# The fourth chunk's scans of a fused two-layer decoder are carried into the next turn's head

## The chip, the cores and the metric

The kernel runs on one core of a Trainium2 chip. The metric is the device time of one execution in microseconds (us). PE is the matmul engine, PEld its weight load, DVE the vector engine, ACT the scalar (activation) engine, POOL the engine GpSimd, SP the engine that issues most DMAs. The engines run their own instruction lists in order and meet at semaphores.

## The reference

Input `x` is 32 sequences of 256 tokens with 256 features; a context of 120 rows belongs to each sequence. Two layers, each sublayer with a residual and a LayerNorm behind it:

```python
x = ln(x + random_feature_product(x))            # norm 1: exp features, 256 x 256
x = ln(x + cross_attention(x, ctx))              # norm 2: 16 heads of 16, 120 keys
for _ in range(3):                               # norm 3: three coupling cycles
    tf = sigmoid(mlp4(out)); out = out + coupling(tf, global) * twist(out)
x = ln(x + mamba(x))                             # norm 4
x = ln(x + (gelu_tanh(x @ ctx.T) * (x @ ctx.T)) @ ctx)   # norm 5
x = ln(x + gate * expert[argmax(router(x))](x))  # norm 6: 8 experts, top 1
```

The costly part is `mamba`: `xr = x @ W_in.T` has 1024 columns, half of them convolved along time (4 taps) and put through silu to give `xc`, half put through silu to give `res`. With `delta = softplus(xc)`, each of 512 channels has 16 states, `h[t] = exp(-delta[t] * a) * h[t-1] + xc[t]**2`, and the output is `(xc * sum_states(h) * silu(res) + D * xc) @ W_out.T`.

## The kernel before

The 32 sequences go through in 16 groups of 2 (512 tokens). The engines run a software pipeline of turns. In one turn, group `f` does norm 1's transposes, attention, norm 2 and the coupling cycles; group `m`, one behind, does mamba; group `b`, two behind, norms 4 and 5 and the routing; group `e`, three behind, the experts on a sorted tile; and group `nxt`, one ahead, starts its features. Twelve middle turns are one hardware loop; there are three turns ahead of it and three behind, and after them a tail over 20 sorted tiles. Each engine's order in a turn is written out by hand in its own `turn` or `turn_` function.

Mamba has 512 channels = 4 chunks of 128 partitions, 16 states each, so 64 scans of 128x512. For scan k = 16 c + n: ACT computes the decay `exp(delta * a)` into slot k % 12 of `a_ring` (`decays`, L1679); DVE scans with it and the square of `xc`, which lies in PSUM bank 3 (`xc2`, written at L1674), into slot k % 6 of `h_ring` (L1247); POOL adds the 16 results of a chunk into `ysum` (L1900) and multiplies by `res` (L1905); DVE adds `D * xc` (the `out` step, L1253), and PE multiplies by `W_out` into banks 6 and 7 (`mamba_out`), on top of the residual. `PLAN` is the order of the 64 scans and 4 outs; `states(m, n)` runs it up to step n, and between such calls DVE does the other groups' work. A ring slot makes an engine wait: decay k for scan k - 12, scan k for add k - 6.

Before the change all 68 steps of `m` lie in one turn. I call the stretch from the turn's last scan to the next turn's first scan the head, and the stretch of scans the body. In the head DVE does rotations 4 and 5 (the third coupling cycle, L1200 to L1203), the last out, norm 3 (L479, L486, L504), norm 1's apply, norm 4's sums (L1275, with the four `mamba_out` chunks in PSUM) and apply (L1286), the convolution for the new `m` (`convolve`, L1224 and L1226, in two halves of two chunks) and 16 maxima of scores for attention (L1159), for which PE alternates scores with `mamba_in` (the product with `W_in`). ACT does softplus, and POOL then `deltas` (L1867). The body begins when the maxima are done. In the body lie norm 5, the routing (`route`, `weigh_expert`, `find_places`, `plan_turn`), `normalize_context` (L1182), norm 2, the rotations of cycles 1 and 2, `values`, `sorted_add` and norms 6 and 1 of other groups. ACT's body has softmax (L1578, 16 slots in pairs), decays between, the coupling cycles (`cycle`, L1611 to L1630) and table loads (L1531, L1643, L1685, L1699). POOL ends a turn with 4 indirect DMAs of `scatter` (L1875) and 4 of `store` (L1885).

## Time and profile before

| | |
|---|---|
| median of 3 runs | 3086.72 us (3083.65 to 3094.2) |
| profiled execution | 3088.2 us, span of its instructions 3086.4 us |
| busy over the span | PE 72%, PEld 46%, DVE 78%, ACT 58%, POOL 53% |
| instructions | DVE 4002, ACT 3206, POOL 1303, PE 10524 |
| DMA | 95.94 MB, mean 31 GB/s |
| mean granted PE clock | 0.806 of full |

An engine's busy share says how full it is on average, and not which wait ends last. The views that follow therefore look at one turn: the waits of the fullest engine, and the order of its instructions. In a timeline the first number is the start in us from the span's start, the second the duration, xN how many like instructions are merged, and the bracket the engine's idle time before it, with what released it.

### The profile page before, as it was taken

Reading aid. Unit: us, or ns where it says so; the run is one execution under the profiler, and the core shown is the slowest. Engines: PE = TensorE matmul, PEld = TensorE weight load, DVE = VectorE, ACT = ScalarE, POOL = GpSimd, SP = SyncE. Lnnn points to the kernel's source line nnn. Section 1 sums busy time; section 2 is a strip of 40 time slices with the busy share of each in tenths; the row PEclk is TensorE's granted clock in tenths of the full one; section 3 lists DMA queues with packets and bytes.
Section 4 is the critical chain, followed back from the end, with each engine's and each line's share of the span. In section 5 each row is a group of like instructions: output and inputs, shape, how many; then the busy total and the mean of one; then the engine's idle time right before and its main releaser. Section 6 shows DMA issues by size and latency. Waiting matters only on the chain. (4 is left out here: it accounts for less than half of the span.)

```text
span 3086.4 us, 40850 instructions
## 1 busy us (share of the span) xinstructions
PE 2232.2 (72%) x10524; PEld 1426.8 (46%) x10524; DVE 2403.0 (78%) x4002; ACT 1790.4 (58%) x3206; POOL 1631.1 (53%) x1303
## 2 busy tenths in 40 slices
PE   6886877868686786868688686868868686865334
PEld 3544544544544454444445344444545444543223
DVE  2268878798888888888888888788888888888933
ACT  1557575646666574666657465665756566575511
POOL 1046465555645555564555566455655645465832
PEclk7867978888888888788788878878887887987567
DMA  3000010010010101001010100101010010101024
GB/s 112 11 8 10 14 31 21 17 44 14 3 53 10 47 17 49 13 10 48 10 55 10 49 13 14 44 10 55 10 49 13 19 39 0 48 1 48 0 69 152
DMA packets 45401, 95.94 MB, mean 31 GB/s; under 512 B 7773, under 2 KB 23327, under 8 KB 44960
## 3 DMA queue, kind: packets, MB, share of 16 engines
q1 hardware_dynamic: 38304, 77.27, 8.0%
q0 software_dynamic: 6912, 16.93, 1.5%
q14 instruction: 158, 1.29, 0.1%
q8 instruction: 27, 0.44, 0.1%
HBM read 76.72 MB, written 20.60 MB: 32 GB/s over the span
## 5 line engine op out<-in xcount | busy, mean ns | idle before, releaser
L1900 POOL TENSOR_TENSOR ysum<-ysum,h_ring 128x512 f32<-128x512 f32 x896 | 1153.4, 1287 | 576.8 <-DVE h_ring L1247 511.6
L1247 DVE TENSOR_TENSOR_SCAN h_ring<-a_ring,bank 128x512 f32<-128x512 f32 x1024 | 1170.5, 1198 | 68.7 <-ACT bank L1674 60.8
L1679 ACT ACTIVATE a_ring<-soft,decay 128x510 f32<-128x510 f32 x1024 | 665.3, 713 | 137.2 <-DVE h_ring L1247 136.3
L682 PE MATMUL bank<-spare,w_cn_w 128*128 128x256 f32 x768 | 261.1, 488 | 324.8 <-ACT spare L1611 316.3
L682 PEld LDWEIGHTS bank<-spare,w_cn_w 128*128 128x128 f32 x768 | 164.7, 238 | 408.6 <-ACT spare L1611 329.4
L1867 POOL TENSOR_TENSOR soft<-xc,soft 128x512 f32<-128x512 f32 x64 | 80.9, 1274 | 453.1 <-ACT soft L1657 453.1
L682 PE MATMUL bank<-x3T,w_winT 128*128 128x512 f32 x512 | 272.9, 666 | 32.4 <-ACT x3T L518 24.1
L1159 DVE TENSOR_REDUCE smax<-bank 128x4 f32<-128x480 f32 x256 | 156.4, 653 | 133.2 <-PE bank L682 133.1
L497 ACT ACTIVATE ln_logv<-ln_mv,eps 128x4 f32<-128x4 f32 x100 | 29.6, 296 | 378.8 <-DVE ln_mv L490 320.6
L682 PE MATMUL bank<-qT,kmask 32*120 32x256 f32 x1024 | 213.1, 509 | 46.8 <-ACT spare L1578 37.7
L682 PE MATMUL bank<-x12T,w_cn_w 128*128 128x256 f32 x768 | 209.1, 428 | 26.0 <-ACT x12T L1564 15.3
L1900 POOL TENSOR_TENSOR ysum<-h_ring 128x512 f32<-128x512 f32 x64 | 81.8, 1277 | 250.8 <-DVE h_ring L1247 250.5
L682 PEld LDWEIGHTS bank<-x12T,w_cn_w 128*128 128x128 f32 x768 | 160.4, 214 | 61.9 <-ACT x12T L1564 21.5
L1578 ACT ACTIVATE spare<-bank 120x512 f32<-120x512 f32 x256 | 138.3, 593 | 86.5 <-PE bank L682 86.2
L682 PE MATMUL bank<-kmask,qT 32*128 32x240 f32 x1024 | 148.6, 410 | 46.2 <-DVE smax L1159 45.4
L682 PEld LDWEIGHTS bank<-x3T,w_winT 128*128 128x128 f32 x512 | 98.4, 208 | 146.6 <-issue 100.7
L682 PE MATMUL bank<-w_woutT,xpad 128*128 128x256 f32 x512 | 142.6, 440 | 29.7 <-DVE xpad L1253 29.7
L682 PEld LDWEIGHTS bank<-kmask,qT 32*128 32x128 f32 x1024 | 92.8, 194 | 129.2 <-DVE smax L1159 80.2
L682 PEld LDWEIGHTS bank<-qT,kmask 32*120 32x120 f32 x1024 | 96.8, 229 | 108.8 <-ACT spare L1578 71.8
L1200 DVE TENSOR_TENSOR qT<-couple,x12T 128x256 f32<-128x256 f32 x96 | 59.3, 618 | 109.5 <-ACT couple L1630 109.5
L682 PEld LDWEIGHTS bank<-w_woutT,xpad 128*128 128x128 f32 x512 | 114.0, 227 | 56.8 <-DVE xpad L1253 30.8
L682 PE MATMUL bank<-w_wo,qT 128*128 128x256 f32 x256 | 87.2, 515 | 70.4 <-DVE qT L1182 70.4
(238 smaller groups left out, 4254.1 us busy)
## 6 DMA issues: line engine op xcount, KB each, us to landing
sorted_weights<-in_expert_w SPq DMA_DIRECT2D x64, 384.0 KB, 3.9
sorted_rows<-sorted_x SPq DMA_DIRECT2D x64, 130.0 KB, 2.4
x0T<-in_xT SPq DMA_DIRECT2D x16, 512.0 KB, 3.3
x<-in_x SPq DMA_DIRECT2D x16, 512.0 KB, 3.3
ctxT<-in_ctxT SPq DMA_DIRECT2D x16, 240.0 KB, 2.5
ctxTb<-in_ctxT SPq DMA_DIRECT2D x16, 240.0 KB, 2.7
ctxb<-in_ctx SPq DMA_DIRECT2D x16, 240.0 KB, 3.2
a_ring<-in_expert_w SPq DMA_DIRECT2D x8, 384.0 KB, 3.8
```

Source lines behind the costliest of these rows:

```text
L497: a.activation(n.logv[:, :], n.mv[:, :, 1], ACT.Ln, bias=eps[:, :]).then_inc(n.log_ready.sem, 1)
L682: return pe.matmul(o, l, r, start=start, stop=stop)
L1159: v.tensor_reduce(smax[:, t, :].rearrange("p (e r h) -> p r e h", e=DC, r=4)[:, r, :, :], bank[u % 3][:, 0:480].rearrange("p (e h k) -> p ...
L1200: cyc_chain.then(v.tensor_tensor(out=turn[:, 0, b, :], in0=couple[:, b, :], in1=z1, op=ALU.mult))
L1247: scanned.then(v.tensor_tensor_scan(h_ring[:, k % HRING, :], a_ring[:, k % RING, :, :].rearrange("p b s -> p (b s)"), xc2, 0.0, ALU.mult, ...
L1578: a.activation(probs[:, s % 4, :, :].rearrange("p k s -> p (k s)"), bank[s % 3][0:KEYS, :], ACT.Exp, scale=1.0 / np.sqrt(DK)).then_inc(pro ...
L1679: a.activation(a_ring[:, k % RING, :, 1:S], delta[:, c, :].rearrange("p (b s) -> p b s", b=NB)[:, :, 1:S], ACT.Exp, scale=decay[:, k:k + 1 ...
L1867: p.tensor_tensor(out=delta[:, c, :], in0=xc[:, c, :], in1=soft[:, c, :], op=ALU.add)\
L1900: p.tensor_tensor(out=total, in0=first, in1=h_ring[:, k % HRING, :], op=ALU.add)\
```

## The change

The plan's 68 steps are cut at step 52. In its own turn, `m` now runs chunks 0 to 2 (48 scans, outs 0 and 1), then scans 0 and 1 of chunk 3. The other 14 scans of chunk 3 and outs 2 and 3 run in the next turn's head (`carried(b, ...)`), between the convolution and the maxima; `len(PLAN)` is reached after the maxima, and only then the new `m` starts its scans. POOL's `add_chunk` for chunk 3 opens the next turn, with the new group's first two `deltas` after its ninth add; `add_bias` and `norms` go behind adds 5 and 9 of the new chunk 0; `scatter` and `store` now follow chunk 2. ACT does the last 8 decays of `b` in the head, copies chunk 3 of `xc` and `res` into `spare` at the turn's end (`keep`), and does norm 4's rstd and copy, and the gelu of the gated product, between the softmax pairs. PE's third and fourth `mamba_out` chunks and norm 4's transposes go behind the scores; `mamba_in` uses banks 4 and 5 alone. Norm 4 on DVE comes after the new group's first 3 scans, its apply after 5, the gated product after 9, norm 5 after 11 and 13, and the routing correspondingly later; `normalize_context(f, 1)` goes ahead of `plan_turn`. Rings grow to 13 and 8 slots, `ysum` to 3; `dynamic_dma_scratch_size` is set to 8192 bytes. ACT's decays stand ready up to 45, 50 and 56 around cycles 2 and 3, where they stood at 48 and 64.

```diff
-RING = 12
-HRING = 6
+RING = 13
+HRING = 8
-SQUARE_AT = (0, 18, 36, 59)
+SQUARE_AT = (6, 18, 36, 50)
+YSUM = (0, 1, 2, 1)
...
+CARRIED = IC - 1
+HALF = AFTER["scan", CARRIED - 1, STATES - 1]
...
+                carried(b, HALF + 8)
+                if m is not None:
+                    convolve(m, b, 0)
+                carried(b, HALF + 10)
+                if f is not None:
+                    maxima(f, 0, 1)
+                carried(b, HALF + 12)
+                if f is not None:
+                    maxima(f, 1, 2)
+                if m is not None:
+                    convolve(m, b, 2)
+                if f is not None:
+                    maxima(f, 2, 4)
+                carried(b, HALF + 14)
+                if f is not None:
+                    maxima(f, 4, 6)
+                carried(b, HALF + 16)
+                if f is not None:
+                    maxima(f, 6, 8)
+                    negate_maxima(f)
+                carried(b, len(PLAN) - 1)
+                if f is not None:
+                    copy_maxima(f)
+                carried(b, len(PLAN))
+                states(m, b, 3)
                 if b is not None:
                     ln4_sum(b)
...
+                states(m, b, 5)
+                if b is not None:
                     ln4_apply(b)
+                states(m, b, 9)
                 if b is not None:
                     gated(b)
+                states(m, b, 11)
                 if b is not None:
                     ln5_sum(b)
+                states(m, b, 13)
                 if b is not None:
                     norm_apply(v, n5, b)
...
+                states(m, b, HALF)
                 if f is not None:
                     rotate(f, 4)
                     rotate(f, 5)
-                states(m, len(PLAN))
-                if f is not None:
                     ln3_sum(f)
                 if nxt is not None:
                     norm_apply(v, n1, nxt)
+                states(m, b, HALF + 2)
...
@@ (ACT)
-            def softmax(g, s0, s1):
+            def softmax(g, b, s0, s1):
...
+                    elif s == 0 and b is not None:
+                        a.wait_ge(scanned.sem, scanned.at(b, len(PLAN)))
...
+            def keep(g):
+
+                a.copy(xc3, xc[:, CARRIED, :]).then_inc(kept_ready.sem, 1)
+                a.copy(res3, res[:, CARRIED, :]).then_inc(kept_ready.sem, 1)
...
+                if f is not None:
+                    softmax(f, b, 0, 2)
+                if b is not None:
+                    norm_rstd(a, n4, b)
+                decays(m, b, 10)
+                if f is not None:
+                    softmax(f, b, 2, 4)
+                if b is not None:
+                    norm_copy(a, n4, b, MB)
+                decays(m, b, 12)
                 if b is not None:
                     gated(b)
+                    nat()
+                if f is not None:
+                    softmax(f, b, 4, 6)
@@ (POOL)
+                if b is not None:
+                    add_chunk(b, None, CARRIED, in_head)
+                elif m is not None:
+                    deltas(m, 0, 2)
                 if m is not None:
+                    for c in range(CARRIED):
+                        add_chunk(m, b, c, in_turn)
@@ (PE, in the attention loop)
+                        if k == 1:
+                            mamba_out(b, None, None, 3, 4)
+                        elif k == 3:
+                            pe.wait_ge(n4.x_ready.sem, n4.x_ready.at(b, NT))
+                            norm_turn(pe, n4, b, MB)
+                        elif k == 4:
+                            gated_in(b)
+                        elif k == 6:
                             gated_out(b)
-                        elif k == 7:
+                        elif k == 9:
                             norm_turn(pe, n5, b, MB)
-                        elif k == 9:
+                        elif k == 11:
                             router(b)
...
-    nc = bacc.Bacc("TRN2", target_bir_lowering=False, num_devices=1)
+    nc = bacc.Bacc("TRN2", target_bir_lowering=False, num_devices=1, dynamic_dma_scratch_size=8192)
```

## Rows read from the trace of the kernel before

**Rows 1.** Windows view: length, busy and count per engine, clock, DMA.

```profile
712.30:2677.00 1964.70, 1486.04 (x7141) 948.62 (x7140) 1643.10 (x2674) 1221.22 (x2190) 1105.57 (x877) 0.83 0.09 27
2094.70:2143.60 48.90, 40.64 (x162) 22.97 (x161) 36.98 (x75) 22.19 (x37) 21.03 (x18) 0.90 0.23 76
2143.60:2271.70 128.10, 94.20 (x494) 63.20 (x493) 111.97 (x171) 88.81 (x162) 79.90 (x63) 0.81 0.03 10
2830.80:2943.20 112.40, 33.22 (x101) 22.99 (x101) 96.67 (x124) 55.12 (x89) 82.96 (x65) 0.60 0.02 5
```

**Rows 2.** Groups of DVE instructions, 712.3 to 2677.0: busy, mean ns, idle before.

```profile
L1247 DVE TENSOR_TENSOR_SCAN h_ring<-a_ring,bank 128x512 f32<-128x512 f32 x704 | 805.9, 1199 | 49.8 <-ACT bank L1674 46.2 <-issue 2.9
L1253 DVE SCALAR_TENSOR_TENSOR xpad<-ysum,w_columns,xc 128x512 f32<-128x512 f32 x44 | 39.7, 902 | 0.0
```

**Rows 3.** Waits of DVE, the same stretch: us in total, times, longest.

```profile
DVE smax L1159 <- PE bank L682: 80.2, 70, 1.7
DVE qT L1200 <- ACT couple L1630: 55.9, 11, 6.1
DVE h_ring L1247 <- ACT bank L1674: 46.2, 33, 2.8
DVE ln_stats L1275 <- issue: 33.0, 20, 2.4
DVE x L479 <- PE bank L682: 31.3, 22, 2.3
DVE x45rows L479 <- PE bank L682: 28.7, 22, 2.2
```

**Rows 4.** Timeline of DVE in one head, 2094 to 2146.

```profile
2094.58 1.42 DVE L1200 TENSOR_TENSOR qT<-couple,x12T 128x256 f32<-128x256 f32 x1
...
2100.13 0.41 DVE L1200 TENSOR_TENSOR qT<-couple,x12T 128x256 f32<-128x256 f32 x1
...
2111.93 1.09 DVE L1275 BATCH_NORM_STATS2 ln_stats<-bank 128x6 f32<-128x256 f32 x3 [2.42 <-issue]
...
2116.76 4.06 DVE L1226 SCALAR_TENSOR_TENSOR soft<-xpad,w_columns,soft 128x512 f32<-128x512 f32 x6
...
2123.77 1.22 DVE L1159 TENSOR_REDUCE smax<-bank 128x4 f32<-128x480 f32 x2 [1.70 <-PE bank L682]
```

**Rows 5.** Timeline of POOL in the same head.

```profile
2093.11 5.42 POOL L1900 TENSOR_TENSOR ysum<-ysum,h_ring 128x512 f32<-128x512 f32 x4
...
2105.38 0.97 POOL L1885 DMA_INDIRECT out<-x,sorted_rows  x1 [0.30 <-issue]
...
2131.16 2.49 POOL L1867 TENSOR_TENSOR soft<-xc,soft 128x512 f32<-128x512 f32 x2 [20.96 <-ACT soft L1657]
```

**Rows 6.** Timeline of PE, head and start of the body.

```profile
2102.64 3.62 PE L682 MATMUL bank<-w_woutT,xpad 128*128 128x256 f32 x8
...
2120.75 1.98 PE L682 MATMUL bank<-x3T,w_winT 128*128 128x512 f32 x4
...
2150.30 3.56 PE L682 MATMUL bank<-ctxb,ug 120*128 120x256 f32 x8
```

**Rows 7.** Timeline of ACT, head and body.

```profile
2132.99 3.76 ACT L1679 ACTIVATE a_ring<-soft,decay 128x510 f32<-128x510 f32 x6
...
2156.46 0.30 ACT L497 ACTIVATE ln_logv<-ln_mv,eps 128x4 f32<-128x4 f32 x1 [3.60 <-DVE ln_mv L490]
...
2204.96 1.28 ACT L1699 ACT_TABLE_LOAD   x1
```

**Rows 8.** Timeline of DVE in the body that follows.

```profile
2197.40 1.62 DVE L504 TENSOR_SCALAR x<-x,ln_mv,ln_rstd 128x256 f32<-128x256 f32 x4 [0.92 <-ACT ln_rstd L499]
2198.95 8.99 DVE L1247 TENSOR_TENSOR_SCAN h_ring<-a_ring,bank 128x512 f32<-128x512 f32 x8
2212.90 0.42 DVE L1200 TENSOR_TENSOR qT<-couple,x12T 128x256 f32<-128x256 f32 x1 [4.96 <-ACT couple L1630]
```

**Rows 9.** Timeline of POOL and DVE at the end of the last mamba turn.

```profile
2923.34 19.79 POOL L1900 TENSOR_TENSOR ysum<-ysum,h_ring 128x512 f32<-128x512 f32 x14 [1.68 <-DVE h_ring L1247]
...
2951.67 1.90 DVE L1286 TENSOR_SCALAR x45rows<-bank,ln_mv,ln_rstd 128x256 f32<-128x256 f32 x4 [1.25 <-DMA sorted_x<-x45rows,slot]
```

More of the change, by code:

```diff
@@ L531, in program @@
         TAIL_OUT = [[bank[0], bank[1]], [bank[2], bank[3]]]
-        IN = [bank[k][:, :] for k in (4, 5, 4, 5, 4, 5, 7, 4)]
+        IN = [bank[k][:, :] for k in (4, 5, 4, 5, 4, 5, 4, 5)]
         def added_after(s):
@@ L971, in turn @@
                     rotate_back(m, 1)
-                if b is not None:
-                    mamba_out(b, None, None, IC - 1, IC)
                 if f is not None:
@@ L1215, in convolve @@
                 v.wait_ge(in_read.sem, in_read.at(g, c0 + 2))
+                if c0 and b is not None:
+                    v.wait_ge(decay_ready.sem, decay_ready.at(b, STEPS))
                 for k in range(TAPS):
@@ L1235, in convolve, with step @@
                     conv_chain.end()
-            def step(g, what, c, n):
+            def step(g, past, what, c, n):
                 k = c * STATES + n
@@ L1264, in states, with carried @@
                 while scanned.n < upto:
-                    step(g, *PLAN[scanned.n])
+                    step(g, past, *PLAN[scanned.n])
+            def carried(g, upto):
+                if g is None:
+                    return
+                if scanned.n is None:
+                    scanned.start(v, g)
+                    scanned.n = HALF + 2
+                while scanned.n < upto:
+                    step(g, None, *PLAN[scanned.n])
                 if upto == len(PLAN):
@@ L1723, in turn_ @@
                     mamba_in(m, 2, IC)
-                if b is not None:
-                    norm_copy(a, n4, b, MB)
+                decays(b, None, STEPS)
+                decays_done[0] = 0
                 if m is not None:
@@ L1760, in turn_ @@
                 if f is not None:
-                    softmax(f, 10, 12)
-                if b is not None:
-                    route(b)
-                decays(m, 18)
+                    softmax(f, b, 10, 12)
+                decays(m, b, 18)
                 if m is not None:
@@ L1795, in turn_ @@
                     keys(nxt)
-                decays(m, 48)
+                decays(m, b, 45)
                 if f is not None:
@@ L1805, in turn_ @@
                     nat()
+                decays(m, b, 56)
                 if nxt is not None:
@@ L1809, in turn_ @@
                     norm_rstd(a, n3, f)
+                if m is not None:
+                    keep(m)
             setup()
@@ L1888, in store @@
                                          bounds_check=B * S - 1, oob_is_err=False).then_inc(k.stored.sem, 16)
-            def add_states(g):
-                for c in range(IC):
-                    total = ysum[:, c % 2, :]
-                    for n in range(1, STATES):
-                        k = c * STATES + n
-                        p.wait_ge(scanned.sem, scanned.at(g, AFTER["scan", c, n]))
-                        if n > 1:
-                            p.wait_ge(summed.sem, summed.at(g, c * ADDS + n - 1))
-                        first = h_ring[:, (k - 1) % HRING, :] if n == 1 else total
-                        p.tensor_tensor(out=total, in0=first, in1=h_ring[:, k % HRING, :], op=ALU.add)\
-                            .then_inc(summed.sem, 1)
-                        if k in DELTA_AFTER:
-                            deltas(g, DELTA_AFTER[k], DELTA_AFTER[k] + 1)
-                    p.wait_ge(summed.sem, summed.at(g, (c + 1) * ADDS))
-                    p.tensor_tensor(out=total, in0=total, in1=res[:, c, :], op=ALU.mult).then_inc(scaled.sem, 1)
@@ L1907, in turn_, with add_chunk @@
-            def turn_(f, m, b, nxt, e):
-                if m is not None:
-                    deltas(m, 0, 2)
-                if f is not None:
-                    add_bias(f)
-                if nxt is not None:
-                    norms(nxt)
-                if m is not None:
-                    add_states(m)
+            def add_chunk(g, past, c, between):
+                total = ysum[:, YSUM[c], :]
+                for n in range(1, STATES):
+                    p.wait_ge(scanned.sem, scanned.at(g, AFTER["scan", c, n]))
+                    if n > 1:
+                        p.wait_ge(summed.sem, summed.at(g, c * ADDS + n - 1))
+                    elif c == 1 and past is not None:
+                        p.wait_ge(n4.sub_ready.sem, n4.sub_ready.at(past, 2))
+                    first = h_ring[:, (c * STATES + n - 1) % HRING, :] if n == 1 else total
+                    p.tensor_tensor(out=total, in0=first, in1=h_ring[:, (c * STATES + n) % HRING, :], op=ALU.add)\
+                        .then_inc(summed.sem, 1)
+                    between(c, n)
+                if c == CARRIED:
+                    p.wait_ge(kept_ready.sem, kept_ready.at(g, 2))
+                p.wait_ge(summed.sem, summed.at(g, (c + 1) * ADDS))
+                p.tensor_tensor(out=total, in0=total, in1=held_c(res, c, res3), op=ALU.mult).then_inc(scaled.sem, 1)
@@ new lines, in turn_, with in_head, in_turn @@
+            def turn_(f, m, b, nxt, e):
+                def in_head(c, n):
+                    if n == DELTAS_AT and m is not None:
+                        deltas(m, 0, 2)
+                def in_turn(c, n):
+                    k = c * STATES + n
+                    if k in DELTA_AFTER:
+                        deltas(m, DELTA_AFTER[k], DELTA_AFTER[k] + 1)
+                    elif k == BIAS_AFTER and f is not None:
+                        add_bias(f)
+                    elif k == NORMS_AFTER and nxt is not None:
+                        norms(nxt)
+                if b is not None:
+                    add_chunk(b, None, CARRIED, in_head)
+                elif m is not None:
+                    deltas(m, 0, 2)
+                if m is not None:
+                    for c in range(CARRIED):
+                        add_chunk(m, b, c, in_turn)
+                else:
+                    if f is not None:
+                        add_bias(f)
+                    if nxt is not None:
+                        norms(nxt)
```

175 lines of the change are left out of this document (77 added, 98 removed).

## The prediction

> **What bounds the kernel now.** The windows view over eleven middle turns [rows 1] comes first: 1964.70 us, so a turn is 178.6 us; that it holds eleven is seen from 704 = 11 x 64 scans [rows 2]. DVE is busy 1643.1 us, 149.4 per turn, more than any other engine (ACT 111, POOL 101), and idle 29.2. DVE's in-order list sets the end: a turn is its busy time plus its waits. The waits [rows 3] say where the 29.2 are: 7.3 per turn in the maxima (80.2 / 11), 5.1 ahead of the first rotation, 4.2 at scans that wait for the square, 3.0 at norm 4's statistics, 2.8 at norm 2's sum, 2.6 at norm 5's sum; the rest is in pieces below 1 us. The one turn that I follow is split by its windows [rows 1] into a head of 48.9 us and a body of 128.1, together 177.0. The change moves DVE work and adds none, so it can win at most those 29.2 us of waits, and anything that makes DVE instructions longer comes off.
>
> The third coupling cycle, which the change is to close up, costs DVE nothing today: no wait ahead of rotation 4, where the row has no bracket [rows 4]. What may be won lies in the head's gaps.
>
> **The head, step by step.** Time 0 is the end of the last scan of chunk 2. A scan has a pitch of 1.12 us (8.99 for 8 [rows 8]), a POOL add 1.355 (5.42 for 4 [rows 5]), a decay 0.63 (3.76 for 6 [rows 7]), and eight POOL DMA issues 10.2 (0.97 + 0.30 each [rows 5]).
> - Rotations 4 and 5: four of the eight instructions take 1.4 beside POOL's adds where the others take 0.41 [rows 4]. Here POOL is nearly caught up, as the last run is 5 scans and not 11, so I take 5.4 instead of 7.0. Norm 3's sums follow without the out between, and the second half waits some 0.6 for its transposes. With norm 1's apply, two scans and norm 3's apply: 14.1.
> - POOL's last adds and product end at 3.7, its DMA issues at 13.9; only then it adds chunk 3.
> - Transposes, copies and two `mamba_in` take 5.8 more, to 19.9. DVE fills this with five scans and out 2, to 20.8. So the gap at norm 4 is gone, and the convolution starts without a wait.
> - First half of the convolution: 4.9 (4.06 for 6 plus the two scalar ones) [rows 4], plus 1.3 for two instructions beside POOL adds: 27.0. Two scans, two maxima, two scans, two maxima: 33.9. Second half 4.9 plus 1.9, because POOL's `deltas` and add 10 now run beside its end: 40.7. In the old head POOL was idle for 20.96 us there [rows 5], and all twelve ran at 0.68.
> - ACT's chain in the same time: 4 decays, two q copies, 4 decays (to 30.5), two tables, two silu, softplus (to 36.6), six decays (to 41.2), table, two silu, then the first `res`. That frees bank 4 at 44.2, and PE's seventh `mamba_in` (1.98 [rows 6]) and scores follow to 48.3. DVE, with four maxima, two scans and two maxima, is there at 47.1: a gap of 1.2, and two of 0.6 between PE and the maxima, 2.4 in all where there were 7.3. I count 3.5.
> - Last maxima 54.8, negation 55.7, scan (3,15) to 56.8, copy. Then out 3 waits for POOL: one add and one product, 2.7 us behind the scan, less the 0.4 of the copy, a new gap of 2.4. First scan of the new group at 60.2.
>
> Without its 16 scans (18.0) and out 2 (0.9) the head is 41.3, against 48.9.
>
> **The body.** Norm 4's work, about 3.8 us of DVE, now lies here. PE needs up to 3.6 for the fourth `mamba_out` [rows 6], hidden by three scans; two scans hide rstd. The gated product waits 0.5 (transposes, copies, product, table, gelu: 10.4 to 14.5, against the four scans' end at 14.0). Norm 5's sum then waits for `gated_out`, which now stands behind the weighing that needs slot 4 of softmax: 2.5, up to 3.6 at the slow speed of [rows 6] (3.56 for eight). Scan 14 waits 0.7 for its decay, because ACT waits again for norm 5's variance as it did for 3.60 [rows 7]; the routing waits 1.4; scan (1,0) waits 1.4 for the square, which stands behind two softplus and a softmax pair. To pay for it, norm 2's 2.8 goes: the second `normalize_context` is ahead of `plan_turn`, whose 4.4 us cover the projection. Norm 2's apply ends at 60.3 after the first scan, against 55.4 in the old turn. From there the chain to rotation 0 is the old one, 13.9 (transposes, copy, six decays, table 1.28 [rows 7], first cycle; 2198.95 to 2212.90 [rows 8]); eight scans hide 9.0, so the wait of 5 stays. After it: 2.3 for the square of chunk 2, 1.1 ahead of rotation 2, and chunks 1 and 2 to the end at 113.5. Cycle 3 is ready at about 109, not late.
>
> Turn: 60.2 + 113.5 = 173.7. The same kind of walk over the old turn, from first scan to norm 2's apply, gives 54.9 against 55.4, about 1% short, so I add 1.6: **175.3 against 178.6, 3.3 us less per turn.** As a ledger: waits of 29.2 become about 23, port encounters in the convolution add 3.2, the rotations give back 1.6.
>
> Costed at nothing: `keep` (two ACT copies of 0.6, while ACT waits for norm 3 for 12 us), POOL's `add_bias` and `norms` behind adds (POOL is 56% busy, and 8 slots of `h_ring` let DVE run ahead), the two more slots, and the smaller DMA scratch. For the last no row has a price; from both sides it is 0 and, if an issue had to wait for the one before to land, 1.3 us for each of 8 issues per turn, on POOL, with chunk 3's first add behind them. I take 0, nearest to the pitch of 1.27 [rows 5].
>
> **The sum.** Fourteen intervals from first scan to first scan win 3.3: -46. The last mamba turn is POOL's: 14 adds take 19.79 [rows 9], a pitch of 1.41, and its 112.40 us [rows 1] get longer by the 10.2 of DMA issues that now stand between chunks 2 and 3, and by some 5 for norms 4 and 5, which attention no longer covers; norm 4 at the end no longer waits for scatter (1.25, with the statistics' earlier start about 3) [rows 9], and the last head wins 4. Together +8. Profiled execution: 3088.2 - 46 + 8 = 3050; it is 1.5 above the median, so 3049 in the median.
>
> **A rule beside it.** The rotations' 1.4 us against 0.41, with POOL's pitch unchanged at 1.355 [rows 4, 5], show that a DVE instruction with two SBUF inputs waits for POOL's, and POOL loses nothing. The Trainium skill ("SBUF — State Buffer", Who interferes with whom) says that such an instruction contends with a GpSimd instruction that reads SBUF, and that whoever comes first holds the shared pair for the whole instruction. On DVE's side the trace agrees (1.42 against 0.41); that POOL gives way in turn is not seen in [rows 5]. By the rule this change is dangerous, as it puts POOL's adds beside twelve such instructions, and the sum would be that of the first rival below, 3120.
>
> **Rivals.**
> - *The convolution meets POOL (slower).* The out step, of the same form as the twelve, averages 0.90 beside POOL [rows 2] and would take up to 1.4, one POOL pitch. With all sixteen of the convolution at 1.4, 12 us are added per turn, not 3.2. For it: chunk 3's adds have nowhere to be but the head. Against it: POOL stops at its ninth add for softplus. It turns the sign where over 6.5 us are lost, that is at nine of sixteen. With eleven of sixteen, 8.2 us: +1.7 per turn, 3088 + 24 + 8 = 3120.
> - *Norm 4's chain in the body.* Four trips DVE, ACT, PE, ACT, DVE now stand in softmax's list; each wait on one delays the softmax pair behind it. For it: the 3.60 of [rows 7]; against it: two to four scans stand between the links. With 3 us more of waits per turn the gain is gone: 3085 to 3100.
> - *The scans fill nearly every gap.* If maxima, norm 5 and the square no longer wait, 13 us of idle time are left with 151 busy: 164, or 14 x -14.6 + 8: 2892. Halfway: 2970. Against it: the gap at rotation 0 and out 3 cannot close.
> - *It doesn't do what it says:* cycle 3 closes up, but its rotations had no wait; this is inside my forecast.
>
> **How the numbers follow.** My forecast 0.52 (3015 to 3080), norm 4's chain 0.23, the convolution's ports 0.15, gaps filled 0.10. A difference below 0.3% (9 us) can't be told from none. Faster: 0.50 of the first, 0.03 of the second, 0.10: 0.63. Same: 0.02 and 0.10: 0.12. Slower: 0.25. The range leaves out the far ends of the ports and of the filled gaps: 2995 to 3105.
>
> **What would show it.** Right: about 175 us per 64 scans, maxima waits near 3.5 per turn, a gap of some 2.4 at L1253 released by L1905, L1226 above 0.8 us on average with DVE busy near 151 per turn, x45rows L479 waiting 2.5 or more, x L479 hardly, and L1200 still waiting 5. Wrong: a mean of L1226 above 1.1 (ports), new waits of DVE on ug, logit and the square beyond 6 us per turn (norm 4's chain), or idle time below 18.

## The result and the profile after

The changed kernel takes **3193.5 us** in the median of four runs (3188.6 to 3201.7), the one before 3086.1 beside it: ratio 1.035 (1.0327 to 1.0374). I forecast 3049, a gain, with 3105 as the upper end. It is a loss of 107 us, beyond every rival that I priced. The profiled execution has a span of 3199.9 us, 113.5 more than before.

The windows view of the changed kernel (columns as in [rows 1]): eleven middle turns, then one head from the end of scan 15 of chunk 2, the 118 us of the body behind it, and the first 50 us of that body.

```profile
732.50:2763.40 2030.90, 1580.41 (x7139) 985.86 (x7139) 1627.23 (x2674) 1237.31 (x2223) 1100.54 (x880) 0.79 0.08 27
2144.20:2210.50 66.30, 44.42 (x152) 22.31 (x152) 53.15 (x80) 34.24 (x56) 34.78 (x29) 0.74 0.18 56
2210.50:2328.50 118.00, 99.81 (x497) 67.45 (x497) 94.85 (x165) 78.21 (x147) 65.30 (x52) 0.81 0.04 11
2210.50:2260.50 50.00, 43.76 (x274) 26.30 (x274) 35.59 (x59) 27.66 (x50) 30.42 (x24) 0.64 0.03 10
```

A turn is 2030.90 / 11 = 184.6 us, against 178.6 in [rows 1] and 175.3 forecast. DVE does the same work in 147.9 us (149.4 before) and idles 36.7 (29.2 before, some 23 in the forecast's ledger). So in sum DVE has no more to do, and the loss is waiting. Head and body are both longer than my walk had them: 66.3 for 60.2, and 118.0 for 113.5.

The equal sum hides one thing that did become slower. Norm 3's apply, whose instructions take 0.40 us each before, has one in every turn that takes 2.07 us, beside POOL's first add. Three instructions of the routing, 0.2 us each where they took 0.95 to 1.22, and the rotations pay it back. The two lines are of the kernel before and of the changed one:

```profile
L504 DVE TENSOR_SCALAR x<-spare,ln_mv,ln_rstd 128x256 f32<-128x256 f32 x44 | 15.1, 402 | 0.0
L520 DVE TENSOR_SCALAR x<-spare,ln_mv,ln_rstd 128x256 f32<-128x256 f32 x44 | 33.2, 814 | 0.0
```

The waits of DVE in those eleven turns (us in total, times, longest), where [rows 3] are those of before:

```profile
DVE smax L1172 <- PE bank L698: 91.8, 44, 5.4
DVE h_ring L1263 <- ACT bank L1715: 64.9, 22, 3.1
DVE qT L1213 <- ACT couple L1669: 56.1, 11, 6.0
DVE logit L1333 <- PE bank L698: 46.5, 11, 4.2
DVE ug L1316 <- ACT ug L1734: 42.8, 11, 3.9
DVE ysum L1269 <- POOL ysum L1960: 24.3, 12, 2.2
DVE x45rows L495 <- PE bank L698: 22.1, 22, 3.2
DVE soft L1239 <- ACT xpad L1676: 16.0, 11, 2.1
```

Divided by 11 and set against the forecast: maxima 8.3 for 3.5, the square 5.9 for 3.7, rotation 0 5.1 for 5, the logits 4.2 for 1.4, `ug` 3.9 for 0.5, out 3 2.0 for 2.4 (24.3 us in twelve waits), norm 5's sum 2.0 for 2.5, the convolution 1.5 for 0. The one on rotation 2 (1.1) didn't come. The differences add up to 12.8, and the 23 of the ledger with them to 35.8 of the 36.7 found; the rest is in pieces below 1 us. They fall into three places: the maxima in the head, the front of norm 5 and the routing in the body, and the square behind them.

The head and the start of the body on DVE in the timeline:

```profile
2157.35 3.02 DVE L520 TENSOR_SCALAR x<-spare,ln_mv,ln_rstd 128x256 f32<-128x256 f32 x4
...
2168.37 1.03 DVE L1239 TENSOR_SCALAR soft<-xpad,w_columns 128x512 f32<-128x512 f32 x2 [1.32 <-ACT xpad L1676]
2169.32 4.05 DVE L1241 SCALAR_TENSOR_TENSOR soft<-xpad,w_columns,soft 128x512 f32<-128x512 f32 x6
...
2191.15 1.22 DVE L1172 TENSOR_REDUCE smax<-bank 128x4 f32<-128x480 f32 x2 [0.84 <-PE bank L698]
2197.70 1.22 DVE L1172 TENSOR_REDUCE smax<-bank 128x4 f32<-128x480 f32 x2 [5.33 <-PE bank L698]
...
2209.84 0.75 DVE L1269 SCALAR_TENSOR_TENSOR ysum<-ysum,w_columns,spare 128x512 f32<-128x512 f32 x1 [2.05 <-POOL ysum L1960]
...
2228.40 0.69 DVE L1316 TENSOR_TENSOR ug<-bank,ug 120x512 f32<-120x512 f32 x1 [3.93 <-ACT ug L1734]
...
2250.09 0.19 DVE L1333 TENSOR_TENSOR logit<-bank,w_rows 128x32 f32<-128x32 f32 x1 [4.23 <-PE bank L698]
...
2254.50 3.44 DVE L1263 TENSOR_TENSOR_SCAN h_ring<-a_ring,bank 128x512 f32<-128x512 f32 x3 [3.10 <-ACT bank L1715]
```

PE in the same stretch:

```profile
2162.43 5.29 PE L698 MATMUL bank<-x3T,w_winT 128*128 128x512 f32 x8 [0.68 <-ACT x3T L534]
...
2193.04 3.63 PE L698 MATMUL bank<-x3T,w_winT 128*128 128x512 f32 x4 [1.91 <-ACT res L1679]
...
2210.64 3.78 PE L698 MATMUL bank<-w_woutT,ysum 128*128 128x256 f32 x8 [1.46 <-DVE ysum L1269]
...
2220.14 1.96 PE L528 MATMUL bank<-w_ident,x45rows 128*128 128x128 f32 x8 [1.43 <-DVE x45rows L1311]
...
2224.45 3.28 PE L698 MATMUL bank<-x45T,ctxTb 128*120 128x256 f32 x8
...
2240.27 1.98 PE L528 MATMUL bank<-w_ident,x45rows 128*128 128x128 f32 x7 [1.01 <-DVE x45rows L520]
...
2246.47 3.58 PE L698 MATMUL bank<-w_router_w,x45T 128*128 128x8 f32 x16
```

And ACT, up to the first `res`, which frees bank 4:

```profile
2183.88 1.13 ACT L1696 ACTIVATE soft<-soft 128x512 f32<-128x512 f32 x2
2186.08 3.77 ACT L1721 ACTIVATE a_ring<-soft,decay 128x510 f32<-128x510 f32 x6 [1.07 <-POOL soft L1921]
2189.88 1.28 ACT L1682 ACT_TABLE_LOAD   x1
2191.17 1.33 ACT L1687 ACTIVATE xc<-soft,w_columns 128x512 f32<-128x512 f32 x2
2192.41 1.06 ACT L1679 ACTIVATE res<-bank 128x512 f32<-128x512 f32 x2
```

Two readings. First, the 5.33 us at the maxima are one chain: the seventh `mamba_in` goes into bank 4, and bank 4 is read by the first `res`, which stands behind softplus, six decays, a table load and two silu. Scores 5 stand behind it on PE. Before, this `mamba_in` had bank 7. The change gives banks 6 and 7 to `mamba_out`, whose third chunk is now summed while the scores run, so the bank had to be taken from elsewhere. Second, the same products have two prices. `mamba_in` of four takes 1.98 in [rows 6] and 3.63 here, `gated_in` 3.28, the router 3.58. The granted clock is 0.74 in this head, where [rows 1] have 0.90, and 0.64 in the 50 us behind it. In the kernel before, the like 50 us of the turn in [rows 1] stand at 0.79 (below). Single turns differ: over the eleven the mean of those 50 us is 0.66 now (0.64 to 0.70) and 0.76 before (0.74 to 0.81). And the head holds a new pause at its start; in the 45 us ahead of the first scan the means are 0.84 now and 0.895 before.

```profile
2143.60:2193.60 50.00, 42.49 (x293) 24.22 (x292) 44.26 (x73) 31.94 (x55) 30.75 (x24) 0.79 0.03 10
```

By stretches of the span, the 113.5 us are 7.8 ahead of the first scan (197.3 to 205.1), 78.7 in the fourteen intervals behind it (2479.6 to 2558.3), 12.7 in the last interval (153.9 to 166.6), and 14.3 from the last first scan to the end (255.6 to 269.9).

### The profile page after: what moved, and what is told of

It is laid out like the page before. It is cut to its first block, busy times and chain, and to the rows that moved or that the text cites. A ratio compares the mean times of both kernels' runs of the same rounds, so it can differ in the third digit from the quotient of the medians.

```text
span 3199.9 us, 41158 instructions
## 1 busy us (share of the span) xinstructions
PE 2376.1 (74%) x10524; PEld 1485.5 (46%) x10524; DVE 2385.3 (75%) x4003; ACT 1814.6 (57%) x3254; POOL 1620.4 (51%) x1303
## 4 chain that ended last, share of the span: by engine, by line
DVE 33%; PE 29%; issue 17%; ACT 11%; POOL 5%; DVEq 2%; SPq 1%; ACTq 0%; DMA 0%; POOLq 0%
PE bank L698 25%; DVE h_ring L1263 13%; PE bank L528 4%; DVE x L520 3%; ACT a_ring L1721 3%; POOL ysum L1954 3%; DVE ln_stats L502 3%; DVE smax L1172 2%; DVE qT L1214 2%; DVE qT L1213 1%; ACT L1568 1%; DVE x45rows L1311 1%; DVE x45rows L520 1%; DVEq L1262 1%; ACT L1682 1%
## 5 line engine op out<-in xcount | busy, mean ns | idle before, releaser
L698 PE MATMUL bank<-x3T,w_winT 128*128 128x512 f32 x512 | 343.1, 815 | 47.1 <-ACT res L1679 36.2
L698 PE MATMUL bank<-qT,kmask 32*120 32x256 f32 x1024 | 240.2, 563 | 33.3 <-ACT spare L1617 25.0
L698 PE MATMUL bank<-spare,w_cn_w 128*128 128x256 f32 x768 | 213.3, 408 | 55.1 <-ACT spare L1650 42.8
L698 PE MATMUL bank<-kmask,qT 32*128 32x240 f32 x1024 | 161.6, 439 | 108.1 <-DVE smax L1172 107.3
L528 PE MATMUL bank<-w_ident,x 128*128 128x128 f32 x384 | 113.2, 439 | 171.6 <-DVE x L520 171.6
L1954 POOL TENSOR_TENSOR ysum<-h_ring 128x512 f32<-128x512 f32 x64 | 81.6, 1275 | 304.3 <-DVE h_ring L1263 304.2
L698 PEld LDWEIGHTS bank<-x3T,w_winT 128*128 128x128 f32 x512 | 124.4, 260 | 203.8 <-issue 139.2
L698 PEld LDWEIGHTS bank<-spare,w_cn_w 128*128 128x128 f32 x768 | 130.3, 193 | 125.5 <-ACT spare L1650 55.9
L528 PEld LDWEIGHTS bank<-w_ident,x 128*128 128x128 f32 x384 | 70.0, 201 | 221.4 <-DVE x L520 207.9
L698 PEld LDWEIGHTS bank<-qT,kmask 32*120 32x120 f32 x1024 | 108.6, 256 | 107.5 <-ACT spare L1617 53.8
L1679 ACT ACTIVATE res<-bank 128x512 f32<-128x512 f32 x64 | 36.1, 588 | 194.0 <-PE bank L698 194.0
```

The lines of the kernel that those rows point to most:

```text
L528: last = pe.transpose(banks[c][:, t * P:(t + 1) * P], n.x[:, t, c * P:(c + 1) * P], ident[:, :])
L698: return pe.matmul(o, l, r, start=start, stop=stop)
L1954: p.tensor_tensor(out=total, in0=first, in1=h_ring[:, (c * STATES + n) % HRING, :], op=ALU.add)\
```

## The experiments

My theory after the result: the loss is the bank of the seventh `mamba_in`, the slow clock of PE, and norm 4's chain between the softmax pairs. Rivals: the pause of PE at the start of the head (7.2 us in the changed kernel, ahead of `rotate_back`) makes the clock fall; the closed-up third cycle takes ACT away from decays and the square. Ratios are to the kernel before on the same chip; the changed kernel has 1.035.

**Is it the pause ahead of the head?** Extra products into a bank that nobody reads, ahead of `rotate_back`:

```diff
+                    if m is not None:
+                        for _ in range(7):
+                            mm(bank[5][:, :], ident[:, :], winT[:, 0, 0:512], True, True)
                     rotate_back(f, 0)
```

> The changed kernel with seven extra 128x512 matmuls per turn on PE, into bank 5 which nobody reads there, in the pause ahead of rotate_back, where PE stands still for 7.2 us (about 0.94 us each at full clock, 6.6 in all). They do no part of the computation. Clock theory: PE comes into the head at a lower granted clock (0.74 against 0.90 before) because cycle 3 now ends early and PE pauses; filled, the head's first two mamba_in take 3.7 us instead of 5.3 and those for chunks 5 and 6 about 1.9 instead of 3.4 and 3.6, and the turn falls from 184.3 by 4 to 8 us, the kernel to 3080 to 3140. Order theory (the waits come from where norm 4's chain and the bank waits stand in the lists): within 1 us per turn of the changed kernel, 3180 to 3210.

Measured: 3195.1 us, ratio 1.0368 (1.0347 to 1.039), a turn of 184.3. The mean clock rose from 0.773 to 0.792, but in the pause itself: the 45 us ahead of the first scan stayed at 0.85 (0.84), and the first pair of `mamba_in` took 5.5 to 6.1 us. So a filled pause doesn't bring the head's clock back, and the rival falls. The run shows one thing more. In eight of the eleven turns the seventh `mamba_in` ran at full speed:

```profile
2188.26 1.99 PE L698 MATMUL bank<-x3T,w_winT 128*128 128x512 f32 x4 [1.19 <-ACT res L1682]
```

The maxima fell with it from 8.3 to 7.0 us per turn, rotation 0 (5.7 for 5.1), the convolution and norm 5's sum took the time back, and nothing was won.

**Is it the third cycle?** ACT's third cycle, at its old place in ACT's list, starts only when norm 6's apply is done:

```diff
+                if after is not None:
+                    a.wait_ge(n6.x_ready.sem, n6.x_ready.at(after, NT))
...
-                    cycle(f, 2 * NB)
+                    cycle(f, 2 * NB, e)
```

> The changed kernel with one wait more: ACT's third coupling cycle starts only when norm 6's apply is done (about 6 us later), so that the cycle ends just ahead of rotation 4 and PE's pause lies ahead of the cycle and not ahead of the head. Nothing else changes. Clock theory: the head's PE instructions are at full speed again, the wait at the convolution (1.3) and part of the 5.3 at the maxima go, 2 to 5 us less per turn, 3120 to 3165, though the edit only delays work. Order theory: no gain, or up to 1 us more per turn, 3190 to 3215.

Measured: 3188.7 us, 1.0341 (1.0318 to 1.0363), turn 184.35, just below the range of the order theory. In this run PE's pause ahead of `rotate_back` is gone and one of 6.1 us stands ahead of the cycle, and the turn is the same. When cycle 3 comes makes no difference, as the prediction said. That the cycle takes ACT away from decays is not tested by a delay; the waits for decays, 0.9 us per turn in the changed kernel, leave little room for it.

**The bank edit alone, in the kernel before:**

```diff
-        IN = [bank[k][:, :] for k in (4, 5, 4, 5, 4, 5, 7, 4)]
+        IN = [bank[k][:, :] for k in (4, 5, 4, 5, 4, 5, 4, 5)]
...
-                    if j == IC + 2:
-                        if b is not None:
-                            pe.wait_ge(n4.xT_ready.sem, n4.xT_ready.at(b, DC))
-                    elif j >= 2:
-                        pe.wait_ge(in_read.sem, in_read.at(g, IC + 1 if j == 2 * IC - 1 else j - 1))
+                    if j >= 2:
+                        pe.wait_ge(in_read.sem, in_read.at(g, j - 1))
```

> The kernel before with one part of the change alone: mamba_in uses banks 4 and 5 alone, each waiting for ACT to have read the product two before it (mamba_in 6 used bank 7). Bank theory: mamba_in 6 waits for the first res, the last maxima wait behind it, 3 to 6 us per turn more: 3130 to 3180. Clock or norm 4 theory: the old head has slack for it, within 1 us per turn: 3080 to 3100.

Measured: 3226.1 us, 1.0442 (1.0424 to 1.0459), above both ranges and slower than the whole change. A turn is 2064.8 / 11 = 187.7, 9.1 more. DVE, PE and ACT of this kernel in one head, in that order:

```profile
2415.80 1.22 DVE L1156 TENSOR_REDUCE smax<-bank 128x4 f32<-128x480 f32 x2 [1.70 <-PE bank L682]
2426.45 1.22 DVE L1156 TENSOR_REDUCE smax<-bank 128x4 f32<-128x480 f32 x2 [9.43 <-PE bank L682]
...
2421.30 3.78 PE L682 MATMUL bank<-x3T,w_winT 128*128 128x512 f32 x4 [5.53 <-ACT res L1637]
...
2420.67 1.06 ACT L1637 ACTIVATE res<-bank 128x512 f32<-128x512 f32 x2
```

One wait of 9.4 us, with nothing among the last maxima to cover it. The edit alone costs some 140 us. In the changed kernel two carried scans stand one pair of maxima ahead of that wait (2187.99 to 2190.3), others farther ahead, and 5.3 are left; the carried scans pay for part of a wait that their own bank allocation made.

**The first `res` read earlier, in the changed kernel** (ahead of softplus and the decays on ACT):

```diff
                     silu_conv(m, 0, 2)
+                    mamba_in(m, IC, IC + 1)
                     nat()
...
-                    mamba_in(m, IC, 2 * IC)
+                    mamba_in(m, IC + 1, 2 * IC)
```

> The changed kernel, but ACT reads the first res product (mamba_in 4, bank 4) right behind the first two silu, ahead of softplus, instead of behind the second two. That frees bank 4 for mamba_in 6 some 10 us earlier. Bank theory: since every mamba_in now uses banks 4 and 5 alone, mamba_in 6 and the last three pairs of scores behind it wait for ACT's chain of softplus, six decays and two tables; the wait of 5.3 at the maxima falls to 2 to 3.5 and the turn by 2 to 3 us: 3150 to 3170. Clock theory: PE's slow mamba_in 5 and 6 (3.4 and 3.6 us where 2.0 is possible) make the wait, and it stays at 4 or more: 3180 to 3200.

Measured: 3189.6 us, 1.0325 (1.0308 to 1.0342), turn 184.4. The longest wait at the maxima fell from 5.3 to 1.7, all of them from 8.3 to 5.6 per turn, and the time didn't follow: it is where the clock theory had it, though the wait fell by more than the bank theory said. The 2.7 us came back elsewhere: norm 5's sum waits 4.0 instead of 2.0, rotation 0 5.9 instead of 5.1, the convolution 1.9 instead of 1.5. With PE's sixth `mamba_in` also moved ahead of scores 3:

```diff
-                    scores(f, 2, 4)
+                    scores(f, 2, 3)
                 if m is not None:
                     mamba_in(m, 5, 6)
...
-                    scores(f, 4, 5)
+                    scores(f, 3, 5)
```

> The changed kernel with the bank edits alone (first res read early, mamba_in 5 ahead of scores 3), without the order edit. Bank theory: the 5.3 at the maxima goes to 3 or less and comes back in full, since PE also no longer stands still for 3.5 us ahead of scores 3: 3135 to 3160. If it acts only with the order edit: 3180 to 3195.

Measured: 3180.6 us, 1.0307 (1.0282 to 1.0331): 13 us of the loss, and not the 34 to 59 that the bank theory expected. The waits of DVE in this kernel, eleven turns:

```profile
DVE qT L1213 <- ACT couple L1669: 66.6, 11, 6.1
DVE h_ring L1263 <- ACT bank L1715: 64.9, 22, 3.1
DVE smax L1172 <- PE bank L698: 56.9, 33, 3.4
DVE logit L1333 <- PE bank L698: 46.5, 11, 4.2
```

The maxima lose 35 us, 3.2 per turn; rotation 0 takes back 1.0, norm 5's sum 1.1, and `ug`, the logits and the square stand as they were. The convolution takes 0.6 more. Time won in the head is for the most part waited away again. That it is the chain of norms 4 and 5 that takes it can't be seen here, but below: with the order edit in place the same bank edits win 53 us.

**The clock.** Extra products of 128x256 into banks that nobody reads at that time, where PE waits for norms 1, 3, 4 and 5:

```diff
+                        spin(5, 5)
                     norm_turn(pe, n1, f, TURN1)
+                    spin(5, 2)
                     norm_turn(pe, n3, m, TURN)
...
+                                spin(1, 3)
                             pe.wait_ge(n4.x_ready.sem, n4.x_ready.at(b, NT))
...
+                                spin(1, 5)
                             norm_turn(pe, n5, b, MB)
```

> The changed kernel with extra 128x256 matmuls, no part of the computation, into banks that are free there, in the waits of PE that the extra block before rotate_back did not touch: 5 and 2 around norm 1's transposes in the head, 3 ahead of norm 4's and 5 ahead of norm 5's transposes in the body. Clock theory: with its pauses filled PE is granted full speed, the products behind it (gated_in 3.2 to 2.0 us, router 3.6 to 1.95, first mamba_in 3.6 to 1.9) get short, the waits at ug and logit fall by 3 us or more together, 3110 to 3170. Order theory: the matmuls are in the way, the same or slower: 3190 to 3230.

Measured: 3139.0 us, 1.0163 (1.0139 to 1.0187): half of the loss is gone by adding work. Its windows view, 50 us behind two first scans (the lowest and the highest clock of eleven turns, whose mean is 0.79), and then PE's timeline behind the second of them:

```profile
2169.20:2219.20 50.00, 46.02 (x294) 27.90 (x295) 38.79 (x65) 29.74 (x55) 32.17 (x26) 0.73 0.03 10
1989.10:2039.10 50.00, 42.74 (x306) 26.88 (x307) 42.98 (x68) 31.68 (x57) 33.34 (x26) 0.86 0.03 10
```

```profile
2018.71 1.41 PE L528 MATMUL bank<-w_ident,x45rows 128*128 128x128 f32 x7 [0.95 <-DVE x45rows L520]
...
2022.32 1.95 PE L698 MATMUL bank<-w_router_w,x45T 128*128 128x8 f32 x16
```

The clock is 0.79 on average where it was 0.66, the router takes 1.95 to 2.02 for 3.58 in all eleven turns, the transposes 1.41 for 1.98. In the waits, the logits fell from 46.5 to 6.1 us in eleven turns and the square from 64.9 to 36.1; `ug` (41.7) and the maxima (85.6) stayed. A faster router thus ends the wait at the logits; the order edit below ends it too, with a slow one. For `ug` the run is no test of the clock in ten turns, as `gated_in` stayed at 3.1 to 3.8 us there: the three products end 2.1 to 3.7 us ahead of norm 4's transposes, and PE stands still again. In the eleventh they end as the transposes begin. There `gated_in` took 1.99 and `ug` waited 1.26 us:

```profile
2544.02 1.99 PE L698 MATMUL bank<-x45T,ctxTb 128*120 128x256 f32 x8
...
2546.68 0.69 DVE L1327 TENSOR_TENSOR ug<-bank,ug 120x512 f32<-120x512 f32 x1 [1.26 <-ACT ug L1745]
```

So in that one turn faster products on PE took away 2.7 of the 3.9 us of `ug`. The clock of the 45 us ahead of the first scan stayed at 0.845, and the first pair of `mamba_in` took 5.4 to 6.0 us: why it takes 5.29 in the changed kernel, where it took 3.70 before, I can't say.

**The order of norm 4's chain.** ACT does softmax slots 4 and 5 ahead of the gelu; DVE takes the gated product and norm 5's sum three scans later and what follows two:

```diff
-SQUARE_AT = (6, 18, 36, 50)
+SQUARE_AT = (6, 16, 36, 50)
...
-                states(m, b, 9)
+                states(m, b, 12)
                 if b is not None:
                     gated(b)
...
                 decays(m, b, 12)
+                if f is not None:
+                    softmax(f, b, 4, 6)
                 if b is not None:
                     gated(b)
                     nat()
-                if f is not None:
-                    softmax(f, b, 4, 6)
-                decays(m, b, 14)
+                decays(m, b, 16)
```

> The changed kernel with norm 4's chain given more cover: ACT does softmax slots 4 and 5 ahead of the gelu of the gated product, and decays 14 and 15 with those ahead of them; DVE does the gated product after 12 scans instead of 9, norm 5's sum after 14 instead of 11, its apply after 15, the routing after 18 instead of 16; the square of chunk 1 comes at decay 16 instead of 18. Order theory: the waits at ug (3.9), logit (4.2) and the square (3.1) fall to 3 together, 6 to 9 us less per turn, 3060 to 3110. Clock theory: PE's slow products move with it, a gain of 2 to 5 us, 3120 to 3165.

Measured: 3158.5 us, 1.0241 (1.0217 to 1.0265), turn 182.3: the time lies in the range of the clock theory, while the waits fell nearly as the order theory had them. DVE's first waits:

```profile
DVE h_ring L1263 <- ACT a_ring L1721: 109.8, 44, 4.4
DVE smax L1172 <- PE bank L698: 87.6, 44, 5.3
```

`ug` (7.2), the logits (8.0) and norm 5's sum are nearly gone and the square is down to 30.8: together 46 us where there were 176. The mean clock is lower than before the edit (0.767 for 0.773), and the router as slow as it was:

```profile
2215.46 3.58 PE L698 MATMUL bank<-w_router_w,x45T 128*128 128x8 f32 x16
```

So logits, `ug` and most of the square can be covered by order alone, without any gain of clock. But decays take 109.8 where they took 9.7: ACT waits for PE's weighing between softmax pairs, and the decays stand behind those waits. 35 us are won net.

**Together.** The order edit, the earlier `res` and the earlier `mamba_in`, in the changed kernel:

> The order edit (-35 us by itself) and the early read of the first res together, and PE does mamba_in 5 ahead of scores 3 instead of behind. If bank and order are separate terms they add: the waits at the maxima fall from 9.6 to 5 or less, the turn from 182.3 to 178 or less: 3080 to 3120. If PE's clock holds both, no more than 10 us below the order edit alone: 3145 to 3160.

Measured: 3105.6 us, 1.0055 (1.0038 to 1.0072), in the range of separate terms. But the terms measured alone don't add up to it. The order edit alone gives 35 us and the bank edits alone 13, both together 88 of the 107, at a mean clock of 0.780. Neither wait ends the turn alone; a gain in one counts only when the other doesn't come up behind it. With the extra products as well:

> The order and bank edits together (3105 us) and the extra matmuls in PE's pauses (which alone gave -54 us). If the three are separate terms: 3105 - 40 to - 54, so 3050 to 3065, 20 to 35 us faster than the kernel before. If the order edit has already taken the waits that the clock made longer: 3085 to 3105.

Measured: 3075.4 us, 0.9966 (0.9954 to 0.9978), turn 177.5. That is above the 3050 to 3065 of three separate terms: the extra products alone gave 54 us, on top of the two edits 30. It is 118 us faster than the change as it stands, and 0.3% ahead of the kernel before, which has no such products; without them the mended change (3105.6) is 0.6% behind.

Then, on top of it, the last two softplus behind the last softmax pair (`DELTA_AFTER` 22 and 26):

> As x9, and ACT does softplus of chunks 2 and 3 (two pairs of 0.6 us each) behind attention's last softmax instead of between softmax pairs; POOL's two deltas follow adds 22 and 26 instead of 13 and 18. If attention's chain on ACT sets when rotation 0 can start, 1.5 to 2.5 us per turn: 20 to 30 us below x9. If DVE's own list sets it, no difference from x9 (within 8 us).

Measured: 3118.3 us, 1.0106 (1.0083 to 1.0129), turn 180.9: 43 us slower, where I had expected a gain or nothing. The waits for decays went from 89.4 to 105.2 us in eleven turns, those of rotation 0 from 55.0 to 60.5. On ACT, the wait for norm 5's transposes grew from 1.45 to 2.5, the sixth softmax pair got one of 1.9 and that of the seventh went from 3.8 to 5.0: between the pairs softplus had filled time in which ACT waited for PE anyway. DVE's waits for decays and rotation 0 are 1.9 of the 3.4 us that a turn lost. DVE is also busy for 1.3 us more: the instructions of norm 5's apply average 1017 ns for 743, those of the same form on `x` 715 for 641. That this comes from POOL's two moved `deltas` is not shown.

**What of it does the kernel before need?** The second `normalize_context` ahead of `plan_turn`, alone:

```diff
+                if f is not None:
+                    normalize_context(f, 1)
                 states(m, 20)
...
-                if f is not None:
-                    normalize_context(f, 1)
```

> The kernel before with one part of the change alone: the second normalize_context stands ahead of plan_turn (behind find_places) on DVE. If norm 2's wait is only a matter of what covers the projection, the waits at x L479 (2.8 us per turn) go and the turn falls by about 2.8 us of 178.6, the kernel by some 35 to 40 us, to 3048. If the chain from norm 2 to rotation 0 takes the gain (the wait there is 5.0 us), less than half of it arrives: over 3070.

Measured: 3087.6 us, 1.0011 (0.9996 to 1.0025). Norm 2's wait left the list of waits; `couple` (25.6 us in eleven turns) and a longer rotation 0 (62.7 for 55.9) took its place. No gain. And extra products in two of its pauses:

```diff
+                        spin(2, 4)
                     mamba_in(m, b, 0, 2)
...
+                        if k == 1 and f is not None:
+                            spin(2, 5)
```

> The kernel before with extra 128x256 matmuls in two of PE's pauses, no part of the computation: 4 ahead of the first mamba_in (a pause of 2.1 us), 5 ahead of the second weighing (2.4 us). If the clock is a cost of the changed kernel above all, because its attention waits more often on norm 4's chain, the old one gains little: 3075 to 3090. If PE's clock costs both alike: 3045 to 3070, by a faster gated_out (3.4 to 2.0 us) and the wait of 2.2 at norm 5.

Measured: 3070.3 us, 0.9946 (0.9927 to 0.9965), clock 0.816 for 0.806, at the edge of the range for a cost that both kernels have. This is the fastest of all, 17 us ahead of the kernel before by nine products per turn whose result nobody reads. It is also 5 us ahead of the mended change with its fifteen: measured alike, with extra products or without, carrying the scans over has won nothing.

## Why the prediction was wrong, step by step

- **The frame held.** A turn is DVE's busy time plus its waits, and the change adds no DVE work: 147.9 + 36.7 = 184.6. What failed is the size of the waits.
- **Start of the head: 2 us short.** POOL's last product ended at 3.9 (3.7 forecast), its eight issues took 10.1 (10.2). But the rotations took 5.9 for 5.4, and norm 3's apply met POOL's first add and took 3.02 us where I had the undisturbed price; I had looked for encounters in the convolution and the rotations only, and in instructions with two SBUF inputs only, while this one has one of full size. Transposes, copies and the first pair of `mamba_in` then took 8.0 for my 5.8: the pair alone took 5.29, where the old head has this row:

```profile
2110.96 3.70 PE L682 MATMUL bank<-x3T,w_winT 128*128 128x512 f32 x8 [2.06 <-ACT x3T L518]
```

  The convolution waited 1.3 where I had no wait.
- **Ports in the convolution: 3.2 us that didn't come.** In this head POOL had no add left during either half: its last ended at 2168.7, the next began at 2174.7, since it waits for scans and DVE scans nothing meanwhile. The six `L1241` took 4.05, as in [rows 4], and their mean over eleven turns is 741 ns (746 before). The `deltas` and the tenth add, which I had put beside its second half, began only as that half ended (2184.6 and later). The rival fell for a reason that I had not weighed: chunk 3's adds follow its scans closely. Where POOL was beside instructions of two SBUF inputs, in out 2 (1.17 us, against 0.75 for out 3) and in the rotations, DVE paid again, and POOL's adds lost nothing (mean 1275 ns, 1288 before). The rule of the Trainium skill ("SBUF — State Buffer", Who interferes with whom), that such instructions contend for a shared port pair, is thus not tested by this convolution, and on DVE's side the trace agrees with it in out 2 and the rotations.
- **The maxima: 8.3 for 3.5, the first of the two terms that failed.** I had named the chain to bank 4, but put the first `res` at 44.2 and got 48.8 (2193.0 less 2144.2), and priced the seventh `mamba_in` at full speed, 1.98 for 3.63. More than that, I looked at this wait only as a gap in the new list of DVE, and never priced the bank edit as a part of its own: it alone costs the old kernel 9.1 us per turn. In the changed kernel the bank edits win 13 us alone and 53 behind the order edit. The slow product alone is not the loss: where the extra products ahead of `rotate_back` brought it to 1.98 us, nothing was won.
- **`ug`: 3.9 for 0.5.** I counted transposes, copies, product, table and gelu, 4.1 us. It took 8.4, from 2220.0 to 2228.4. PE does a pair of weighings between the transposes and `gated_in` (2.4 us), which I left out of the walk, and `gated_in` took 3.28. The order edit covers both (0.7 left); in the one turn in which PE did all of this at full speed, 1.3 were left without it.
- **The logits: 4.2 for 1.4, and the square: 5.9 for 3.7.** The extra products take them to 0.6 and 3.3, and the order edit, at a lower clock and with the router still at 3.58, to 0.7 and 2.8. So they are slow products with too few scans ahead of them, and either cure works. I had priced norm 5's front from rows of a stretch at full speed.
- **Norm 4's chain as a rival** had the right mechanism, 0.23 of the chance, and the wrong price: I gave it 3 us per turn. `ug`, logits and square are together 8.4 above my walk. This is the second term that failed. I had its waits for ACT and DVE, and not the products of attention that stand on PE between its links, nor that PE, with new waits among them, does them at the lower clock.
- **What the two terms are worth.** Mended together, in order and banks alone, they give back 88 of the 107 us at a mean clock of 0.780, near the changed kernel's 0.773 and below the old one's 0.806. Where the remaining 19 us lie is not shown; the largest wait left is the one for decays, 10 us per turn, which the order edit itself makes. The clock is a cost that both kernels pay: filled waits give 30 us on the mended change and 17 on the kernel before.
- **Right:** rotation 0 at 5.1 (5), out 3 at 2.0 (2.4), norm 2's wait gone, decay wait 0.9 (0.7), norm 3's half 0.6, cycle 3 worth nothing. But norm 2's 2.8, which I booked as a gain, is none: alone in the kernel before it gave nothing, and its time reappeared in other waits.
- **The sum.** Fourteen intervals gave +78.7 for -46. The ledger of the forecast didn't close either: its 23 us of waits belong to the walk of 173.7 us, and the 175.3 that I forecast hold 24.3. The last interval and the end gave +27 for +8. The scatter and store between chunks 2 and 3 are there (10.0 us), norm 4's apply comes 130.4 us after the last first scan for 120.8, and the last interval is 12.7 longer, which I had as a gain of 4. The start, +7.8, wasn't in my sum at all; with the `res` and `mamba_in` edits together it is +2.4, with the `res` edit alone still +7.7, and the bank edit alone in the old kernel gives +3.3, so part of it is the banks and the place of the sixth `mamba_in`.

Left open: what the head's lower clock hangs on, how much of the end's 27 us is clock, and where the last 19 us of the loss lie. The two larger rings and the smaller DMA scratch were not tried alone.

## What to carry to other kernels

Price each resource that a reordering takes away, a PSUM bank above all, as an edit of its own in the old kernel: who read it last, what stands ahead of that reader, and who queues behind the writer. A walk over PE's work needs two prices for each product, and the slow one wherever the change puts a wait of PE into a stretch that had none. In these runs the waits of an in-order engine didn't add up: two chains were worth 35 and 13 us alone and 88 together, so try them together too, and expect a wait removed alone to come back at the next one. And give the old kernel every cure that the new one gets before you compare them.

## What the chip showed that I had not expected

- Work added to PE in its waits makes the kernel faster: 54 us on the changed kernel (0.773 to 0.815 mean clock), 17 us on the kernel before (0.806 to 0.816). Where it is put decides: seven products of 128x512 ahead of `rotate_back` raised the mean clock by 0.019 and the time not at all.
- The same sixteen products of the router took 3.58 us at a granted clock of 0.64 over its 50 us, and 1.95 at 0.86: a factor of 1.84, near the two levels of 1.2 and 2.4 GHz, in a stretch whose mean shows neither.
- A DVE instruction with one SBUF input of full size can pay beside POOL as well. One `TENSOR_SCALAR` of norm 3's apply took 2.07 us in every turn instead of 0.40. In the head shown it began at 2157.66, during POOL's last DMA issue, and ended at 2159.73, when POOL's first add (2158.28 to 2159.56) was done; that add took its usual 1.28 us.
